# Residual stage: another order of sums, another engine for the normalising and half stores in the last two of sixteen batches

## The edit

In the last two batches (14 and 15) VectorE adds the experts' rows first (`moe_first`), for 14 as well as 15. Batch 14 then takes the MLP from its PSUM bank (`bank_second`). Batch 15 adds each block's MLP and takes that block's statistics before it goes to the next block (`last_second`). GpSimd still computes the inverse roots of both, but VectorE normalises both, after the statistics of batch 15. SyncE stores each of the two in two halves of two blocks.

```diff
--- before.py
+++ after.py
@@ -1078,6 +1078,7 @@
             rs2_ready = sem("rs2_ready")
             res_ready = sem("res_ready")
             stored = [sem(f"stored{i}") for i in range(2)]
+            ending = [sem(f"ending{i}") for i in range(2)]
             moe_v = moe_dram.rearrange("(b p j) d -> p b (j d)", p=P, j=J)
             out_v = out.rearrange("b (p j) d -> p b (j d)", j=J)
 
@@ -1146,7 +1147,8 @@
 
                 for b in range(NB):
                     factor(b, b % 2)
-                    norm(b, b % 2)
+                    if b < NB - 2:
+                        norm(b, b % 2)
 
             def vector(ve):
                 def first(b, k):
@@ -1171,7 +1173,7 @@
                                                 ALU.mult, ALU.add).then_inc(y2_ready, 1)
                     end(b, u)
 
-                def last_first(b, u, k):
+                def moe_first(b, u, k):
                     ve.wait_ge(y0_ready, J * (b + 1))
                     ve.wait_ge(moe_loaded[k], (b // 4 + 1) * 16)
                     wait(ve, y2_ready, J * (b - 3))
@@ -1179,21 +1181,44 @@
                         ve.scalar_tensor_tensor(y1[:, k, j], moe[:, k, j], coef_all[:, b, j, 2:3], y0[:, u, j],
                                                 ALU.mult, ALU.add).then_inc(y1_ready, 1)
 
-                def last_second(b, u, k):
+                def bank_second(b, u, k):
+                    ve.wait_ge(out2_done, b + 1)
                     wait(ve, res_ready, J * (b - 1))
                     for j in range(J):
                         ve.wait_ge(y1_ready, J * b + j + 1)
-                        ve.wait_ge(last_done, j + 1)
-                        ve.scalar_tensor_tensor(y2[:, u, j], psum[j][:, 0:D],
+                        ve.scalar_tensor_tensor(y2[:, u, j], psum[4 + k][:, j * D:(j + 1) * D],
                                                 coef_all[:, b, j, 0:1], y1[:, k, j],
                                                 ALU.mult, ALU.add).then_inc(y2_ready, 1)
                     end(b, u)
 
+                def last_second(b, u, k):
+                    wait(ve, res_ready, J * (b - 1))
+                    wait(ve, mean2_ready, b)
+                    for j in range(J):
+                        ve.wait_ge(y1_ready, J * b + j + 1)
+                        ve.wait_ge(last_done, j + 1)
+                        ve.scalar_tensor_tensor(y2[:, u, j], psum[j][:, 0:D], coef_all[:, b, j, 0:1], y1[:, k, j],
+                                                ALU.mult, ALU.add).then_inc(y2_ready, 1)
+                        ve.wait_ge(y2_ready, J * b + j + 1)
+                        ve.bn_stats(st2[:, j], y2[:, u, j]).then_inc(st2_ready, 1)
+                    spread_of(b, u)
+
+                def norm(b, u, waits):
+                    ve.wait_ge(mean2_ready, b + 1)
+                    ve.wait_ge(rs2_ready, b + 1)
+                    wait(ve, stored[u], (b // 2) * 16)
+                    for j in range(J):
+                        ve.tensor_scalar(res[:, u, j], y2[:, u, j], mean2[:, u, j:j + 1], rs2[:, u, j:j + 1],
+                                         ALU.subtract, ALU.mult).then_inc(waits, 1)
+
                 def end(b, u):
                     wait(ve, mean2_ready, b)
                     for j in range(J):
                         ve.wait_ge(y2_ready, J * b + j + 1)
                         ve.bn_stats(st2[:, j], y2[:, u, j]).then_inc(st2_ready, 1)
+                    spread_of(b, u)
+
+                def spread_of(b, u):
                     ve.wait_ge(st2_ready, J * (b + 1))
                     moments(ve, st2, mom2, var2, mom2_step, MS * b)
                     ve.tensor_scalar(mean2[:, u], mom2[:, :, 0], 0.5, None, ALU.mult).then_inc(mean2_ready, 1)
@@ -1204,13 +1229,15 @@
                 def step(b, u, k):
                     if late(b + 1) and b > EARLY + 1:
                         res_low(ve, b + 1, 1 - u)
-                    if b <= NB:
+                    if b < NB:
                         first(b - 2, (k - 2) % 4)
-                    if b == NB:
-                        last_first(NB - 1, 1 - u, (k - 1) % 4)
                     for q in range(ended(b - 1), ended(b)):
-                        if q < NB - 1:
+                        if q < NB - 2:
                             second(q, q % 2, q % 4)
+                        elif q < NB - 1:
+                            moe_first(q, q % 2, q % 4)
+                            moe_first(q + 1, (q + 1) % 2, (q + 1) % 4)
+                            bank_second(q, q % 2, q % 4)
                         else:
                             last_second(q, q % 2, q % 4)
 
@@ -1219,6 +1246,8 @@
                 res_low(ve, EARLY + 2, EARLY % 2)
                 for b in range(EARLY + 2, NB + 2):
                     step(b, b % 2, b % 4)
+                norm(NB - 2, (NB - 2) % 2, ending[0])
+                norm(NB - 1, (NB - 1) % 2, ending[1])
             def sync(sp):
                 def load_moe(b):
                     wait(sp, y2_ready, J * (b - 3))
@@ -1232,11 +1261,18 @@
                 for b in range(NB):
                     if b + 4 < NB:
                         load_moe(b + 4)
-                    sp.wait_ge(res_ready, J * (b + 1))
-                    sp.dma_start(out_v[:, b:b + 1], res[:, b % 2].rearrange("p j d -> p (j d)"))\
-                        .then_inc(stored[b % 2], 16)
+                    if b < NB - 2:
+                        sp.wait_ge(res_ready, J * (b + 1))
+                        sp.dma_start(out_v[:, b:b + 1], res[:, b % 2].rearrange("p j d -> p (j d)"))\
+                            .then_inc(stored[b % 2], 16)
+                    else:
+                        for n in range(2):
+                            sp.wait_ge(ending[b % 2], 2 * (n + 1))
+                            sp.dma_start(out_v[:, b, 2 * n * D:2 * (n + 1) * D],
+                                         res[:, b % 2, 2 * n:2 * (n + 1)].rearrange("p j d -> p (j d)"))\
+                                .then_inc(stored[b % 2], 16)
                 for k in range(2):
-                    sp.wait_ge(stored[k], 16 * NB // 2)
+                    sp.wait_ge(stored[k], 16 * (NB // 2 + 1))
 
             return sync, tensor, scalar, vector, gpsimd
```

## What the kernel has to compute

```python
rh = jax.nn.gelu(attn_out @ res_inter_w + res_inter_b, approximate=True)
res_mlp_out = rh @ res_output_w + res_output_b
coef = jax.nn.softmax(attn_out @ res_coef, axis=-1)
out = res_mlp_out * coef[:, :1] + moe_out * coef[:, 1:]
out = out + residual
...
x = _layernorm(x + _L0_ffn_ref(x, ...), axis=-1)   # (x - mean) / sqrt(var + 1e-5)
```

## Where the time went without the edit

| | |
|---|---|
| measured | 445.54 us median of 3 runs (445.09 to 445.82) |
| profiled execution | 447.51 us, span 445.7 us |
| mean granted clock of TensorE | 0.968 |
| PE busy | 408.9 us (92% of the span) |
| DVE (VectorE) busy | 323.3 us (73%) |
| ACT (ScalarE) busy | 302.2 us (68%) |
| POOL (GpSimd) busy | 291.8 us (65%) |
| L1144, POOL writes `res` | x64, 56.6 us busy, 895 ns mean |
| `out<-res` stores | x16, 256.0 KB each, 2.0 us to landing |

### Profiler output for the unedited kernel

The page is one execution under the profiler, slowest core; times in us unless marked ns, Lnnn a source line. Parts: engine busy times, 40 slices in busy tenths (PEclk is TensorE's granted clock), DMA queues, the critical chain, the costliest instruction groups (busy, mean ns, idle before and its releaser), DMA issues. The chain is left out here.

```text
span 445.7 us, 8153 instructions
## 1 busy us (share of the span) xinstructions
PE 408.9 (92%) x2365; PEld 326.0 (73%) x2365; DVE 323.3 (73%) x1141; ACT 302.2 (68%) x614; POOL 291.8 (65%) x300
## 2 busy tenths in 40 slices
PE   4799999999999999988939999999999999999960
PEld 3567767777777777757728888888877999999950
DVE  4646777777788887755329999999983489876760
ACT  2457877788777777758528788878767666666620
POOL 3414578888777777776510567666766299998764
PEclk9799999999999999999969999999999999999995
DMA  5725134444111110400033223322210314333111
GB/s 184 250 97 209 48 107 136 152 154 144 53 61 54 53 32 31 123 7 5 9 87 98 88 85 115 114 65 82 66 42 24 111 61 137 96 124 101 43 43 47
DMA packets 26514, 39.42 MB, mean 88 GB/s; under 512 B 4656, under 2 KB 9905, under 8 KB 26470
## 3 DMA queue, kind: packets, MB, share of 16 engines
q1 hardware_dynamic: 21412, 34.35, 24.1%
q0 software_dynamic: 4096, 4.08, 3.1%
q10 hardware_dynamic: 962, 0.47, 0.4%
HBM read 22.10 MB, written 21.23 MB: 97 GB/s over the span
## 5 line engine op out<-in xcount | busy, mean ns | idle before, releaser
L997 POOL DMA_INDIRECT moe_dram<-e_out,s_in x64 | 66.9, 1046 | 57.2 <-ACT e_out L946 41.0
L212 POOL DMA_INDIRECT slots_dram<-rows,slot_all x64 | 63.4, 991 | 39.3 <-DVE slot_all L639 24.3
L177 PEld LDWEIGHTS bank<-res_out,h 128*128 128x128 f32 x480 | 62.1, 191 | 6.1 <-ACT h L163 1.3
L177 PE MATMUL bank<-res_out,h 128*128 128x128 f32 x480 | 63.2, 276 | 0.3
L163 ACT ACTIVATE h<-bank,vecs 128x512 f32<-128x512 f32 x64 | 43.2, 683 | 29.1 <-PE bank L158 28.9
L1144 POOL TENSOR_SCALAR res<-y,mean,rs 128x128 f32<-128x128 f32 x64 | 56.6, 895 | 2.7 <-issue 2.3
L372 PE MATMUL bank<-probT,x_in 128*128 128x512 f32 x128 | 57.6, 593 | 0.8 <-issue 0.8
L500 ACT ACTIVATE prob<-bank,nmax 128x512 f32<-128x512 f32 x64 | 43.8, 687 | 19.0 <-DVE nmax L600 19.0
L935 ACT ACTIVATE h<-bank,vecs 128x512 f32<-128x512 f32 x64 | 44.0, 688 | 15.9 <-PE bank L886 11.4
L600 DVE TENSOR_REDUCE nmax<-bank 128x1 f32<-128x512 f32 x64 | 43.8, 691 | 8.0 <-PE bank L363 8.0
L1038 DVE TENSOR_TENSOR hL<-h,hH 128x512 fp32r<-128x512 f32 x64 | 45.1, 704 | 2.2
(11 more groups left out here) (158 smaller groups left out, 1032.2 us busy)
## 6 DMA issues: line engine op xcount, KB each, us to landing
slots_dram<-empty_t SPq DMA_DIRECT2D x4, 1056.0 KB, 6.5
s_in<-slots_dram SPq DMA_DIRECT2D x16, 264.0 KB, 2.7
xt_in<-x_T SPq DMA_DIRECT2D x16, 256.0 KB, 3.0
x_in<-x_tok SPq DMA_DIRECT2D x16, 256.0 KB, 2.7
moe_dram<-zero_t SPq DMA_DIRECT2D x4, 1024.0 KB, 5.3
moe<-moe_dram SPq DMA_DIRECT2D x16, 256.0 KB, 2.9
out<-res SPq DMA_DIRECT2D x16, 256.0 KB, 2.0
wi_in<-inter_w SPq DMA_DIRECT2D x8, 256.0 KB, 3.1
```

Source lines behind the costliest of these rows:

```text
L177: mm = pe.matmul(R, h2[:, u, c, j * P:(j + 1) * P], res_out[:, c], start=False, stop=(c == IC - 1), skip_group_check=True)
L212: po.indirect_dma_start(out=slots_dram, out_offset=bass.IndirectOffsetOnAxis(ap=slot_all[:, b, j:j + 1], axis=0), in_=rows[:, b, j], in_of ...
L997: po.indirect_dma_start(out=moe_dram, out_offset=bass.IndirectOffsetOnAxis(ap=s_in[:, t % RING, j, D:D + 1].bitcast(U32), axis=0), in_=e_o ...
```

## Expected

TensorE bounds the kernel up to the last expert row, then GpSimd sets the end of a serial tail. Normalising ends 3.2 us earlier, the 5.9 us behind the last `res` stay: 442.3 us, range 441.6 to 443.2.

## Measured

New time over old: 0.9913, so faster.

The changed kernel takes 441.18 us (median of 5 runs, 440.52 to 443.21), the kernel before 445.54 us (median of 5, 444.38 to 445.82). The ratio is 0.9913, 95% interval 0.9886 to 0.9941: 4.4 us faster.

A forecast was written before the change was run, and what follows sets the result against it.

The forecast's parts named there:

- GpSimd is the resource that sets the end: Serial tail: GpSimd, still normalising batch 14, starts batch 15's root only at 435.49 and writes `res` until 439.80.
- the price of the moved work: Normalising batches 14 and 15: a 128x128 block takes VectorE about 0.29 us, GpSimd 0.78; four take about 1.1 us.
- The last `res`: End of batch 15's normalising: VectorE finishes about 436.6 against GpSimd's 439.80, 3.2 us earlier.
- summing the experts' rows first: Batches 14 and 15: almost nothing; VectorE's wait for TensorE becomes one for ScalarE's `y0`, ending only at 427.06.
- the block-by-block ending: Batch 15: each bn_stats waits for its sum; 1.9 us becomes about 2.4, statistics end near 434.3 instead of 433.83.
- the 5.9 us: Tail from the last `res` at 439.80 to the span's end at 445.7, kept unchanged in the forecast.
- half stores: Last stores of batches 14 and 15: half the bytes in the last store save perhaps 0.2 us.
- queueing: Four stores within two microseconds may queue on SyncE or share the DMA engines, taking back the 0.2 us.
- the smaller last transfer: Last store at the span's end: half the bytes, perhaps 0.2 us saved.
- worst case: Small 1 KB-per-partition stores queue and VectorE's dependent-block waits cost over half a microsecond each, eating all 3.2 us: 446.5 us.

The follow-up runs named there:

- swap of engines alone: Kernel before with only the normalising of batches 14 and 15 moved to VectorE, behind its other work; stores whole, old order: 440.63 us against 445.25.
- everything but the swap: Changed kernel with GpSimd normalising batches 14 and 15 again, signalling the half stores: 445.55 us against 445.44, ratio 0.9997.

## Looking back

### Why the prediction got the direction and most of the size, and what it missed

The prediction was 442.3 us, range 441.6 to 443.2, a gain of 3.2 us from moving the last two normalisations from GpSimd to VectorE. The kernel measured 441.18 us, 4.4 us faster than before and 0.4 us below the range.

**Main cause.** The gain is GpSimd's last instruction ending sooner. The span does not end with the last store; it ends when GpSimd's closing drain is over (the row DRAIN of its sequencer at the end of the program), 5.6 to 5.7 us behind GpSimd's last instruction. Before, that instruction was the normalising of batch 15 (ended 439.80 in a span of 445.7 us); after, it is the small inverse root (ended 432.82 in a span of 438.7 us). The two profiles reached the first matmul of batch 15's second layer 2.6 us apart, so times are counted from there to the end of the span, and this is called the last stretch. In it GpSimd's last instruction ended after 13.85 us before and after 9.47 us with the change: 4.4 us, the measured gain. An added GpSimd instruction of 1.0 us behind all results, which nobody waits for, lengthened this stretch from 15.35 to 17.6 us (the kernel took 443.72 us). Leaving GpSimd's last root out shortened it to 12.6 us (438.03 us). Delaying the last stores by 1.0 us changed nothing (15.3 us, 441.41 us).

**Right: GpSimd is the resource that sets the end, and moving the normalising off it is the gain.** The prediction meant GpSimd as the writer of the last result, though, and not by its drain. With the swap of engines alone the kernel took 440.63 us against 445.25; with everything but the swap it took 445.55 against 445.44.

**Right: the price of the moved work.** Four blocks were priced at 1.1 us on VectorE; they took 1.11 us a batch, against 3.12 on GpSimd. The last `res` was forecast 3.2 us earlier; it came 13.85 - 10.68 = 3.17 us earlier in the last stretch (which lasted 19.75 us before and 15.35 after). On this the Trainium skill, "GPSIMD Engine Reference", section "When to use GPSIMD", gives VectorE as the engine for elementwise work and calls GpSimd's one-input operations "roughly line-rate". The advice agrees with the trace; the rate does not for these 128x128 blocks, 0.78 us each on GpSimd and 0.28 on VectorE.

**Right: summing the experts' rows first brings nothing.** In the kernel before, VectorE waited for TensorE ahead of batch 14's first sum:

```profile
426.11 1.13 DVE L1162 SCALAR_TENSOR_TENSOR y<-bank,coef_all,y 128x128 f32<-128x128 f32 x4 [2.62 <-PE bank L177]
```

This wait of 2.62 us turned into one of 2.04 us for ScalarE's weighted residual of batch 15, and the sum for batch 15 starts 1.15 us into the last stretch instead of 1.20; batch 14's statistics end only 0.1 us sooner (5.02 against 5.15 us in). VectorE's freed time was eaten by the next operand it needed.

**Right: the block-by-block ending costs about half a microsecond.** First sum to end of statistics went from 2.78 us (431.05 to 433.83) to 3.29 (428.39 to 431.68). With the four sums and then the four statistics put back, it was 2.8 us again and the last stretch 14.9 us instead of 15.35. Nothing could be won by it, for TensorE had ended all four blocks (427.64) before VectorE began on the first (428.39).

**Wrong: the 5.9 us were counted from the last write of `res`.** The prediction read 445.7 - 439.80 = 5.9 us as the path from the last result through its store to the span's end, and kept it behind a `res` that ends 3.2 us sooner. The number was right and hung on the wrong event. Before, GpSimd wrote the last `res`, so the last result and GpSimd's last instruction were the same row, and one trace could not tell them apart. The change parts them: VectorE ends `res` at 434.03, GpSimd ends 1.21 us earlier at 432.82, and the 5.9 us count from GpSimd. That is the missing 1.2 us. The kernel before had the hint: SyncE's queue had seen the last store land and reached its own drain at 442.1, 3.5 us ahead of the end.

**Of no weight: half stores, queueing, the smaller last transfer.** The prediction gave them 0.2 us off, which queueing might take back. Its worst case, that queueing and VectorE's waits eat the whole 3.2 us, it put at 446.5 us, but by its own sum that case is 445.5; it did not come. SyncE waited 1.4 us for the last half store and 1.7 for the whole one, but it was done 2.6 us before the end (436.0 of 438.6). These 0.3 us would show only where GpSimd ends early: without its last root the store path did set the end, 2.2 us behind the last `res`.

### What to carry to other kernels

Before pricing a tail, look at the closing rows of every engine's sequencer, not only at the last busy instruction: the one that is done last sets the span. Here that was GpSimd's drain in seven of eight profiles, and the store path had slack: 1.0 us more on it cost nothing. Let GpSimd finish early; here even a small GpSimd instruction off the data path counted from its end with 5.6 us behind it. Where one row is at once the last result and the last instruction of its engine, write down both readings and what each makes of a change that parts them.

### What the runs showed of the hardware that was not expected

GpSimd's closing drain ended 5.6 to 5.7 us behind its last instruction in all eight profiles, whether that was a 128x128 normalising or a root of 128x4. VectorE's ended within 0.1 us of its last result in the kernel after (433.1 + 1.03 against 434.03), and SyncE's took 7 ns. What GpSimd does in those microseconds no run here shows. The Trainium skill, "VectorE: DVE Perf Modes", section "The DRAIN you can't avoid", tells of boilerplate drains of about 12 ns on all five engines around a kernel; SyncE's 7 ns is of that order, GpSimd's 6.7 to 8.7 us, which count from the start of its last group of instructions, are not, and they lie inside the measured span. Whether these rows are the drains that the page means, no run here shows.

From 15 to 25 us, TensorE's granted clock was 0.66 in three of the eight profiles (the kernel before and two changed variants) and 1.00 in the five others. The three reached the first matmul of batch 15's second layer at 425.64 to 425.95 us, the five at 423.35 to 424.17, which is why the last stretch was compared and not the span.
